# A selective scan on five engines: two more drives on the TensorE, B's rows turned there, and another order of loads and loops

### What does this kernel compute?

```python
A = -jnp.exp(A_log)                                  # 256 channels x 16 states
def step(h, inp):
    dt_t, B_t, C_t, u_t = inp
    dA = jnp.exp(dt_t[..., None] * A)
    h = dA * h + (dt_t * u_t)[..., None] * B_t[:, None, :]
    y = jnp.einsum('bds,bs->bd', h, C_t)
    return (h, y)
h0 = jnp.zeros((Bsz, di, D_STATE), x.dtype)
_, ys = jax.lax.scan(step, h0, (T(dt), T(Bm), T(Cm), T(u)))
y = jnp.swapaxes(ys, 0, 1) + D_param * u
y = y * _silu(z)
return jnp.einsum('ble,de->bld', y, out_proj_w)
```

### What was edited?

The 16 places are coupled anew. The TensorE makes the drives of ten places (1, 3, 5, 6, 8, 9, 11, 12, 14, 15), GpSimd that of place 13, and the VectorE those of places 0, 2, 4, 7 and 10. A drive on the TensorE now waits for the scan of the TensorE's drive before it. The decays of its places have two buffers in SBUF in turn, those of the other places stay in PSUM. B's rows are loaded as rows (one DMA), turned by the TensorE in four transposes a pair, and kept by one ScalarE copy; ScalarE lays 40 diagonals a pair where it laid 32. B is kept in PSUM three times a pair where it was four. The gate of the pair before stands after place 1 and no longer after place 2. The rows of inner and steps are asked for half a pair or more earlier. At the start, the first rows are asked for ahead of the weights. The TensorE's loop holds six pairs a turn; the loops of the other engines still hold two.

```diff
@@ -794,24 +794,40 @@
     BLOCKS = PAIR // HALF
     PLACES = STATES
     LEAD = 4
-    EARLY = 3
-    ORDER = [m // 2 + (m % 2) * (STATES // 4) for m in range(STATES // 2)]
-    POOL_DRIVES = (6, 14)
-    PE_DRIVES = tuple(range(1, PLACES, 2))
-    DVE_DRIVES = [p for p in range(PLACES) if p not in POOL_DRIVES + PE_DRIVES]
+    EARLY = 2
+    AT = ((0, 2), (1, 3), (4, 7), (5, 6), (8, 9), (10, 13), (11, 12), (14, 15))
+    PE_COUPLES = (1, 3, 4, 6, 7)
+    B_COUPLES = (0, 2, 5)
+    FIRST_PE = 2 * len(B_COUPLES)
+    ON_PE = STATES - FIRST_PE
+    POOL_DRIVES = (13,)
+    PE_DRIVES = tuple(p for o in PE_COUPLES for p in AT[o])
+    OTHERS = [p for p in range(PLACES) if p not in PE_DRIVES]
+    DVE_DRIVES = [p for p in OTHERS if p not in POOL_DRIVES]
     NDVE, NPOOL, NPE = len(DVE_DRIVES), len(POOL_DRIVES), len(PE_DRIVES)
-    COUPLES = NPE // 2
+    COUPLES, NB = len(PE_COUPLES), len(B_COUPLES)
     LAYS = 2 * BLOCKS
-    LAG = 5
-    FIRST_PE = STATES // 2
+    LAID_FROM = 5
+    AT_A_TIME = 3
+    STEPS = COUPLES * LAYS // 2
+    DRIVEN_AT = {1: 5, 2: 6, 3: 8, 5: 9, 6: 11, 8: 12, 9: 14, 11: 15}
+    KEEP_B = {2: 1, 8: 2}
 
     def couple(p):
 
-        return (p // 4) * 2 + p % 2
+        return next(o for o, places in enumerate(AT) if p in places)
 
     def half_of(p):
 
-        return p % 4 // 2
+        return AT[couple(p)].index(p)
+
+    def first_state(o):
+
+        return 2 * B_COUPLES.index(o) if o in B_COUPLES else FIRST_PE + 2 * PE_COUPLES.index(o)
+
+    def lay_place(step):
+
+        return LAID_FROM + step * PLACES // STEPS
...
-        decay_sb = [sc.sb(f"decay_sb{j}", [P, PAIR]) for j in quarters]
-        kept_decay = [tile[:, :].rearrange("p (b t) -> p b t", b=2) for tile in decay_sb]
+        decay_sb = [[sc.sb(f"decay_sb{r}{j}", [P, PAIR]) for j in quarters] for r in range(2)]
+        kept_decay = [[tile[:, :].rearrange("p (b t) -> p b t", b=2) for tile in pair] for pair in decay_sb]
...
-        bT = [sc.sb(f"bT{s}", [P, BLOCKS, STATES - FIRST_PE]) for s in slots]
+        b_rows = [sc.sb(f"b_rows{s}", [STATES, PAIR]) for s in slots]
+        bT = [sc.sb(f"bT{s}", [P, BLOCKS, ON_PE]) for s in slots]
         diag = [sc.sb(f"diag{w}", [P, 2, BLOCKS, HALF]) for w in range(COUPLES)]
...
             def _(sp):
+                def load_weights():
+                    for i in range(2):
...
                 def load(t, s):
-                    n = number(t, s)
                     for tile, x in ((inner[s], U), (steps[s], DT)):
                         load_row(t, s, tile, x, ins_in[s])
+
...
                 def load_columns(t, s):
 
-                    for q in range(BLOCKS):
-                        move_rows(sp, bT[s][:, q, :],
-                                  rates[bass.ds(number(t, s), 1), FIRST_PE:, 0, q * HALF:(q + 1) * HALF]
-                                  .rearrange("a n t -> t (a n)"), bT_in[s], allow_slow_non_contiguous=True)
+                    sp.dma_start(b_rows[s][0:ON_PE, :],
+                                 rates[bass.ds(number(t, s), 1), FIRST_PE:, 0, :].rearrange("a n c -> (a n) c")
+                                 ).then_inc(b_rows_in[s], 16)
...
-                    sp.wait_ge(parted, counted(t, s, o // 2 * 4 + 2 + o % 2) + 1)
+                    sp.wait_ge(parted, counted(t, s, AT[o][1]) + 1)
...
                 def pair(t, s):
-                    final = is_job(t, s, PAIRS - 1)
+                    final, last_two = is_job(t, s, PAIRS - 1), is_job(t, s, PAIRS - 1) or is_job(t, s, PAIRS - 2)
                     if not is_job(t, s, 0):
 
                         if not final:
 
-                            sp.wait_ge(laid, number(t, s) * COUPLES * LAYS)
-                            sp.sem_inc(asked, 1)
-                            sp.wait_ge(y_ready, number(t, s) * KH)
-                            sp.sem_inc(asked, 1)
                             sp.wait_ge(decay_ready, number(t, s) * PLACES * 2)
                             sp.sem_inc(asked, 1)
-                            load_columns(*job_after(t, s))
-                            load(*job_after(t, s))
+                            load_twice(*job_after(t, s))
 
                         sp.wait_ge(gated_ready, number(t, s))
                         sp.sem_inc(asked, 1)
                         if not final:
                             load_row(*job_after(t, s), gates[1 - s], SZ, gates_in[1 - s])
-                    if not final:
-                        for o in range(len(ORDER)):
-                            if o == 2:
-                                spread_dtu(*job_after(t, s))
-                                if not is_job(t, s, 0):
-                                    store(*job_before(t, s))
-                            refill(t, s, o)
-                    else:
+                    if final:
                         store(*job_before(t, s))
+                        return
+                    for at, o in enumerate(sorted(range(len(AT)), key=lambda o: AT[o][1])):
+                        if at == 2:
+                            spread_dtu(*job_after(t, s))
+                            if not is_job(t, s, 0):
+                                store(*job_before(t, s))
+                        if at == 4 and not last_two:
+
+                            sp.wait_ge(columns_turned, number(t, s) + 1)
+                            sp.sem_inc(asked, 1)
+                            sp.wait_ge(y_ready, (number(t, s) + 1) * KH)
+                            sp.sem_inc(asked, 1)
+                            load_columns(t + 1, s)
+                            load(t + 1, s)
+                        refill(t, s, o)
...
                 load(0, 0)
                 load_columns(0, 0)
-                for o in range(len(ORDER)):
+                load_weights()
+                load_twice(0, 0)
+                load_rates(0, 0, 0)
+                spread_dtu(0, 0)
+                for o in range(1, len(AT)):
                     load_rates(0, 0, o)
-                    if o == 1:
-                        spread_dtu(0, 0)
                 load_columns(0, 1)
                 load(0, 1)
+                load_twice(0, 1)
...
+                def turn_columns(t, s):
+
+                    pe.wait_ge(b_rows_in[s], (t + 1) * 16)
+                    if not is_job(t, s, 0):
+                        pe.wait_ge(turned_kept, number(t, s) * KH)
+                    pe.sem_inc(seen, 1)
+                    for q in range(BLOCKS):
+                        of = ROWS * D + q * ON_PE
+                        last = pe.transpose(aux_ps[0:HALF, of:of + ON_PE], b_rows[s][0:ON_PE, q * HALF:(q + 1) * HALF],
+                                            ident[0:ON_PE, 0:ON_PE])
+                    last.then_inc(columns_turned, 1)
+
                 def turn(t, s, k):
 
                     pe.wait_ge(dtu_ready, number(t, s) + 1)
+                    if k == 0:
+                        pe.wait_ge(columns_kept, number(t, s) + 1)
                     if k:
                         pe.wait_ge(turned_kept, number(t, s) * KH + k)
...
+                    before = PE_DRIVES[x - 1] - (PLACES if x == 0 else 0)
...
-                        pe.wait_ge(scanned, scans(counted(t, s, p) - 2, j))
+                        pe.wait_ge(scanned, scans(counted(t, s, before), j))
...
                         project(*job_before(t, s))
-                    make_drive(t, s, LAG)
+                    if not final:
+                        turn_columns(*job_after(t, s))
                     pe.wait_ge(y_ready, (number(t, s) + 1) * KH)
                     for p in range(PLACES):
-                        if p and p + LAG in PE_DRIVES:
-                            make_drive(t, s, p + LAG)
+                        if p in DRIVEN_AT:
...
                         make_drive(*job_after(t, s), 3)
+                turn_columns(0, 0)
                 for k in halves:
                     turn(0, 0, k)
                 for p in (1, 3):
                     make_drive(0, 0, p)
-                all_jobs(pe, PAIRS, pair)
+                pair(0, 0)
+                with pe.Fori(0, (PAIRS - 2) // 2, AT_A_TIME) as i:
+                    for j in range(AT_A_TIME):
+                        pair(i + j, 1)
+                        pair(i + j + 1, 0)
+                pair(TURNS - 1, 1)
                 project(TURNS - 1, 1)
...
                 def feed(t, s, p):
 
-                    n = 2 * ORDER[couple(p)]
+                    n = first_state(couple(p))
+                    on_pe = p in PE_DRIVES
+                    alike = PE_DRIVES if on_pe else OTHERS
+                    x, apart = alike.index(p), 2 if on_pe else 1
+                    before = alike[x - apart] - (PLACES if x < apart else 0)
+                    out = kept_decay[x % 2] if on_pe else decay
                     for j in quarters:
                         dt = twice_dt[s][:, half_of(p), j, :].rearrange("p (b t) -> p b t", b=2)
                         q = 2 * half_of(p) + j
```

(108 more changed lines are left out.)

7 lines of the change are left out of this document (5 added, 2 removed).

### What does the profiler show before the change?

One profiled execution on the slowest core, in us unless ns is written; L12 is line 12 of the kernel. 1 busy time (PEld: TensorE's weight loads), 2 busy tenths in 40 slices (PEclk: granted clock), 3 DMA queues, 4 the chain that ended last, 5 costly groups with the idle time before them and its releaser, 6 DMA issues. The chain is left out here.

```text
span 3543.7 us, 87507 instructions
## 1 busy us (share of the span) xinstructions
PE 2968.0 (84%) x26826; PEld 1908.4 (54%) x26826; DVE 2504.9 (71%) x3668; ACT 2079.9 (59%) x4428; POOL 2053.7 (58%) x1279
## 2 busy tenths in 40 slices
PE   8968956778787777878775976999798985999999
PEld 4546644445444444544443764666576863555555
DVE  2447758999999999999996874444453355555665
ACT  2237867788788887888884753444343453343443
POOL 2228877999999999999997531222110121222222
PEclk9979978999999999999998967999898976999999
DMA  2225548666666666666662420101101123333332
GB/s 87 76 82 207 212 176 182 162 154 153 160 153 153 160 153 156 164 160 163 160 159 64 129 72 20 25 25 26 29 24 31 44 62 70 75 74 74 74 74 51
DMA packets 353388, 378.86 MB, mean 107 GB/s; under 512 B 192907, under 2 KB 310029, under 8 KB 349197
## 3 DMA queue, kind: packets, MB, share of 16 engines
q1 hardware_dynamic: 353292, 377.67, 41.7%
HBM read 261.21 MB, written 79.74 MB: 96 GB/s over the span
## 5 line engine op out<-in xcount | busy, mean ns | idle before, releaser
L1245 POOL TENSOR_TENSOR scan.part<-scan.state,scan.bc 128x992 f32<-128x992 f32 x512 | 1156.5, 2289 | 20.1 <-DVE scan.state L1197 19.5
L1031 PE MATMUL scan.drive_ps<-scan.diag,scan.dtuT 124*64 124x124 f32 x8192 | 541.3, 277 | 162.3 <-DVE scan.state L1197 143.7
L1031 PEld LDWEIGHTS scan.drive_ps<-scan.diag,scan.dtuT 124*64 124x64 f32 x8192 | 461.5, 139 | 344.8 <-issue 344.4
L986 PE MATMUL scan.y_ps<-scan.part,scan.fold 128*64 128x496 f32 x2048 | 517.7, 594 | 115.7 <-POOL scan.part L1245 115.3
L1197 DVE TENSOR_TENSOR_SCAN scan.state<-scan.decay_sb,scan.drive_ps 128x496 f32<-128x496 f32 x512 | 575.2, 1163 | 0.3 <-issue 0.3
L1081 ACT ACTIVATE scan.decay_sb<-scan.twice_dt,scan.a_neg 128x494 f32<-128x494 f32 x512 | 353.9, 704 | 168.7 <-DVE scan.state L1197 168.5
L1197 DVE TENSOR_TENSOR_SCAN scan.state<-scan.decay_ps,scan.drive 128x496 f32<-128x496 f32 x384 | 430.4, 1160 | 0.3 <-ACT scan.decay_ps L1081 0.3
L2688 POOL TENSOR_TENSOR moe2.accT<-moe2.accT,moe2.wy 128x256 f32<-128x256 f32 x217 | 157.5, 726 | 441.4 <-DVE moe2.wy L2655 441.4
L2612 ACT ACTIVATE moe2.hid<-moe2.hid_ps,moe2.b 128x256 f32<-128x256 f32 x496 | 208.3, 471 | 340.6 <-PE moe2.hid_ps L2561 340.6
L1081 ACT ACTIVATE scan.decay_ps<-scan.twice_dt,scan.a_neg 128x494 f32<-128x494 f32 x512 | 336.2, 665 | 58.8 <-DVE scan.state L1197 58.5
L1098 ACT ACTIVATE scan.diag<-keep.ident,scan.bT 124x124 f32<-124x124 f32 x1024 | 343.8, 384 | 36.8 <-DMA scan.bT<-rates 36.2
(11 more groups left out here) (292 smaller groups left out, 5001.3 us busy)
## 6 DMA issues: line engine op xcount, KB each, us to landing
scan.bc<-rates SPq DMA_DIRECT2D x256, 248.0 KB
spill<-min.kept SPq DMA_DIRECT2D x32, 992.0 KB, 3.9
scan.twice_dt<-spill SPq DMA_DIRECT2D x128, 248.0 KB, 6.1
scan.bc<-rates SPq DMA_DIRECT2D x256, 124.0 KB
scan.twice_dtu<-scan.dtu SPq DMA_DIRECT2D x128, 248.0 KB, 7.1
moe2.gates<-spread SPq DMA_DIRECT2D x62, 512.0 KB, 6.2
spill<-min.steps SPq DMA_DIRECT2D x32, 496.0 KB, 2.6
scan.inner<-spill SPq DMA_DIRECT2D x32, 496.0 KB, 3.6
```

The costliest lines, as they stand in the source:

```text
L986: last = pe.matmul(y_ps[lanes[j], half_of(p), 0:PAIR], fold[:, :], part[p % DEPTH][:, j, :], start=False, stop=(p in (PLACES - 3, PLACES - ...
L1031: last = pe.matmul(drive_ps[lanes[i], j, q * HALF:(q + 1) * HALF], dtuT[s][0:HALF, k, q, lanes[j]], diag[w][0:HALF, i, q, :], start=True, ...
L1245: pool.tensor_tensor(part[p % DEPTH][:, :, :], state[p % DEPTH][:, :, :], over_tiles(bc[o][:, 1, :], 2), ALU.mult).then_inc(parted, 1)
```

### How fast was the old version?

| what | value |
|---|---|
| median of three runs | 3544.3 us |
| profiled execution | 3546.25 us |
| its span | 3543.7 us |
| TensorE clock over it | 0.934 |
| GpSimd, VectorE, TensorE, ScalarE busy from 1000 to 1100 us | 100.00, 98.89, 80.07, 81.24 us |
| first scan, last weighing by C | start 548.8 us, start 1917.3 us |

### What happened to the run time?

New time over old: 0.9938, so faster.

| what | before | after |
|---|---|---|
| median, eight runs each | 3545.48 us (3541.84 to 3551.82) | 3522.99 us (3518.14 to 3534.72) |
| ratio, 95% interval | | 0.9938 (0.9924 to 0.9953) |
| profiled execution, its span | 3546.25, 3543.7 us | 3518.29, 3516.6 us |
| first scan, gate of the last pair | 548.82, 1921.67 us | 541.77, 1891.65 us |

The account below looks back on a forecast made before the run. GpSimd bounds the old pair at 42.77 us, the VectorE the new at 41.2, with waits 41.9. Saving 28 us over 32 pairs and 8 at the start: 3544 - 28 - 8 = 3508 us, range 3484 to 3538.

Parts of the forecast that it names:

- the first two steps of the prediction: In a pair, GpSimd (19 products, 42.77 us) sets the old pace; one product less each, the VectorE sets 41.2 us.
- The 0.6 to 0.8 us a pair over the floor: Allowance on top of the VectorE's 41.2 us a pair for idle time and the TensorE's ordered waits, giving 41.9 us.
- a filled TensorE: TensorE in a pair: added drives and transposes on 33.66 us make about 38.4 of 41 us, its order tying drives to scans.
- a pause of the VectorE at place 12: Nothing stands on the VectorE between the scans of two TensorE drives there, so some 0.3 us are idle.
- The start: Before the first scan (548.82 us): one row load replacing 7.64 us of column issue, and the new order, bring it about 8 us earlier.
- The rival that the prediction named: TensorE, filled and waiting in order, becomes the chain: 43.2 us a pair, about 3550 us; chance of slower 0.09.

### Why was the prediction right, and where it was not?

**The main cause of the gain.** GpSimd did 19 products in a pair and had no pause, the VectorE stood half a microsecond behind. The change takes one product off each. With only those two products left out of the kernel before, it took 3497.1 us instead of 3544.3, and its pair 41.13 us instead of 42.77, all of it VectorE work. With GpSimd's alone left out it took 3532.4 us. So the first two steps of the prediction, that GpSimd paces the old kernel and that the VectorE's 41.2 us are the new floor, were right. Of the 47 us that the two products are worth, the changed kernel keeps half: its pairs take 0.75 us more than the 41.13, and the turns of a loop cost some more.

**The 0.6 to 0.8 us a pair over the floor.** The size was right (a pair took 41.83 us, 41.88 in the mean away from the loop's turns), the reason was wrong, so this term came out by luck. The prediction put it on a filled TensorE and a pause of the VectorE at place 12, between the scans of two TensorE drives. The TensorE was less full than it said: 36.80 us busy in a pair, where its sum gave 38.4. With 14 of 16 matmuls of one TensorE drive left out the pair stayed at 41.81 us, with a VectorE drive left out at 41.84. What sets it is a ring that comes back to its start once a pair: the gate, the scans of two places and a drive on the VectorE, 15 products of GpSimd, one sum on the TensorE, the next gate. With the gate one place later, which takes one scan out of the ring, a pair took 41.40 us wherever the TensorE's clock held (three pairs). The pause at place 12 exists (0.17 us idle, where 0.3 was expected) but lies beside the ring. That later gate isn't a gain either: the kernel took 3542.6 us. In its trace the TensorE idles 1.4 to 2.1 us ahead of the projection and in most pairs is then granted the lower of its two clock levels for a while; 7 of the 20 us lie in the turns of its loop. That the pause brings the clock down is likely but not shown, since two pairs with 2.13 us of it kept the full clock. The Trainium skill, "TensorE: Matmul & The Clock Gate", Part 1, has these two levels as 1.2 and 2.4 GHz; the changed kernel's trace agrees, with granted shares of 0.52 and 1.00 and 3.44 against 1.92 us for the same projection.

**The loop, which the prediction left out.** It has no term for the loop of six pairs a turn. At each turn the changed kernel's TensorE stalls for 2.9 to 3.3 us, and the four pairs with a turn took 6.7 us more in all. With two pairs a turn and nothing else altered, the changed kernel took 3545.8 us: the larger body is worth 22.9 us here, all of the net gain. In the kernel before the same larger body costs 12.6 us (3560.1 against 3547.6). The two go together: with eight drives the body of two pairs was not fetched again (51 packets on the TensorE's instruction queue), with ten it is (180), about 9 packets a turn, and every turn then stalls for 3.0 to 3.5 us. Once that is so, fewer turns are cheaper. What makes the fetch cost what it does was not taken apart further: with part of one drive left out the stalls were 4.0 to 4.3 us.

The Trainium skill, "Runtime: NRT & Kernel Launch", section "Instruction fetch mechanics", says that the TensorE holds 128 KiB of instructions, refilled in blocks of 16 KiB, and that a taken branch waits for a fetch when its target lies outside the current window of two such blocks. The packets agree with the size of a block, at 16.4 KB each (2.95 MB in 180), and the 9 fetched in a turn are more than the eight blocks that 128 KiB make. The window of two blocks doesn't agree: the loop of the kernel before has 348 matmuls and 344 weight loads a pair, so 1,384 in a turn, which at the section's 256 instructions a block is an estimated 5.4 blocks, and it was neither fetched again nor stalled. Here the measurement decides. In the changed kernel the same estimate gives 6.5 blocks (415 and 413 a pair), less than the 9 fetched; where between the two the limit lies was not measured.

**The start.** Forecast 8 us earlier, measured 7.05 us (first scan at 541.77 instead of 548.82 us). How much of it is the one row load in place of the column loads, and how much the new order, was not run apart.

**The sum.** Forecast 3508 us, measured 3522.99, inside the range of 3484 to 3538. The pairs without a turn gave 0.89 us each (42.77 less 41.88), as forecast, but the turns took 6.7 back: from the first scan to the last gate the traces differ by 23.0 us where 28 were forecast. Of the missing 15 us that is 5. Another 2.9 us were lost behind the last gate, where the rest of the program took 1624.95 instead of 1622.0 us in the two profiled executions, 1 us at the start, and 1.5 us lie in the kernel before, whose median over eight runs is 3545.48. The last 4.7 us are the distance of the profiled execution (3518.29 us, the fast end of the runs) from the median, which the traces don't explain. The rival that the prediction named, a filled TensorE that becomes the chain at 43.2 us a pair, did not come; but with two pairs in a turn of the loop, and so ten turns more, the changed kernel took 3545.8 us, no faster than before.

**Not split further.** The lighter DMA traffic (the packets fell from 353,388 to 223,646) and the double decay buffers were not run alone. The leave-out runs get more than the whole gain without either, so neither is needed to explain it; what they add stays open.

### What carries over to other kernels?

Busy time per engine gives a floor, not the pair: look for a chain that comes back to itself, here through an instruction that gathers a whole round and stands early in the next, and add up its links. Before moving work to an engine that has slack, look whether its loop body still stays where it is held: the packets on its instruction queue tell, and one stall a turn can eat the gain; when the body is lost anyway, make it long, and when it is kept, leave it short. When an instruction is moved to loosen such a chain, look at the TensorE's granted clock afterwards: here the pair's chain got shorter and the kernel 20 us slower.

### What was not expected of the hardware?

- The stall at a loop's turn is about the same for a body of two and of six pairs (3.0 to 3.5 and 2.9 to 3.3 us in the changed kernel), and the clock fell behind each of the changed kernel's four: 0.52 granted in the 4 us after the first.
- Six pairs a turn in the kernel before raised the TensorE's instruction packets from 51 to 139 and made it 12.6 us slower, though the TensorE idles 9 us in each of its pairs: the stall fell where the VectorE waits for a drive.
- With the gate one place later the TensorE stood idle 1.4 to 2.1 us ahead of the projection, and in 23 of 26 pairs without a turn its clock fell to the lower level (0.94 granted in the mean, against 0.99). Two pairs with 2.13 us idle kept the full clock, so the pause by itself doesn't settle it.
